# First coupling call: the update of x by GpSimd in eight sums for each tile, in place of one long sum by VectorE

### What does this kernel compute?

```python
def _L0_ffn_ref(x, ...):
    gf = _global_net(x.mean(axis=1, keepdims=True), ...)
    out = x
    for _ in range(3):
        tf = _coupling_net(out, ...)          # 4 matmuls, gelu, sigmoid
        combined = 0.7 * gf + 0.3 * tf
        coupling = 0.1 + adaptive_range * (combined - 0.5) * 2.0
        out = out + coupling * _twist(out)    # twist: [p_r, -p_i, -o_r, o_i]
    return out

x = x + 0.5 * _L0_ffn_ref(_layernorm(x), ...)   # first coupling call ("a")
x = x + _L0_attn_ref(_layernorm(x), ...)
x = x + 0.5 * _L0_ffn_ref(_layernorm(x), ...)   # second coupling call ("b")
x = x + 0.5 * _L1_ffn_ref(_layernorm(x), ...)
x = x + _L1_attn_ref(_layernorm(x), ...)
x = x + 0.5 * _L1_ffn_ref(_layernorm(x), ...)
```

### What was edited?

In the first call (`call == "a"`) the sum x + m1, one VectorE instruction over 128 x 4096 in f32 for each tile, is taken out of VectorE's program and put into GpSimd's as eight instructions over 128 x 512 each (`pool_x`). GpSimd waits for the last part of m1 (`upw`), and for tile 3 for the reload of x. The last of the eight raises a new semaphore, `xupa`, and all that waited for `xup` of call a now waits for `xupa`. The four calls of `pool_x` are placed among the DMA issues of GpSimd. The second call is as it was.

```diff
--- before.py
+++ after.py
@@ -159,7 +159,7 @@
 SIGS = ["mats", "vec", "eps", "x0", "x0b", "x0c", "x0d", "x1", "x2", "x3", "xre", "cn1", "cn1b", "cn2", "cn3", "w4", "gcl",
         "lncast", "lnmean", "lnmu", "lnsq", "lnsqf", "lnE2", "lnsa", "lnvar", "lnrs", "lnsub", "lnu",
         "gacc", "gx", "gmm", "gh", "gs", "tg", "coef", "nu", "l1", "y", "h1", "l2", "h2", "l3", "h3", "z", "tz", "c",
-        "cw", "mixw", "mix", "upw", "xup", "wv0", "wv0b", "wo0", "wm0",
+        "cw", "mixw", "mix", "upw", "xadd", "xupa", "xup", "wv0", "wv0b", "wo0", "wm0",
         "qa0", "qa1", "qa2", "qd0", "qd1", "qd2", "qd3", "qsa", "qsd", "qsum", "qmm", "qthr",
         "qp0", "qp1", "qp2", "qp3", "qlt", "qout", "qst0", "qst1",
         "mg", "mev", "vg", "vev", "qg", "qev", "qsq", "qn", "qmax", "qb", "qneg", "sc", "exp", "msk", "sm", "rl",
@@ -417,6 +417,16 @@
         for i, v in ((0, 1e-5), (3, 50 * LN2), (4, math.log(0.5)), (5, math.log(1.02)), (6, math.log(1.03 / 8))):
             G.memset(sb["scal"][:, i:i + 1], v).then_inc(*s["eps"].up(i))
 
+    def pool_x(self, t):
+        s, G, sb = self.s, self.G, self.sb
+        G.wait_ge(*s["upw"].ge("a", t, 5))
+        if t == 3:
+            G.wait_ge(*s["xre"].ge())
+        m1 = sb[f"Y{t % 2}a"]
+        for c in range(8):
+            xc = sb["x"][:, t, c, :]
+            G.tensor_tensor(xc, xc, m1[:, c, :], ALU.add).then_inc(*(s["xupa"].up("a", t) if c == 7 else s["xadd"].up(t, c)))
+
     def pool_ffn0(self, call):
         s, G, sb = self.s, self.G, self.sb
         if call == "a":
@@ -433,16 +443,20 @@
         if call == "b":
             return
         G.dma_start(sb["w4r"], self.wsrc("cn_w4r")).then_inc(*s["w4"].dma())
+        self.pool_x(0)
+        self.pool_x(1)
         G.wait_ge(*s["qsd"].ge(31))
         G.dma_start(sb["wo0"], self.wsrc("l0wo")).then_inc(*s["wo0"].dma())
         G.wait_ge(*s["qsa"].ge(31))
         G.dma_start(sb["wvT1"], self.wsrc("l0wvT")[:, :, 0:768]).then_inc(*s["wv0"].dma())
+        self.pool_x(2)
         G.wait_ge(*s["wv0"].ge())
         G.wait_ge(*s["l1"].ge("a", 63))
         G.dma_start(sb["wvT2"], self.wsrc("l0wvT")[:, :, 768:1024]).then_inc(*s["wv0b"].dma())
         G.dma_start(sb["wqT"], self.wsrc("l0wqT")).then_inc(*s["wm0"].dma("q"))
-        G.wait_ge(*s["xup"].ge("a", 1))
+        G.wait_ge(*s["xupa"].ge("a", 1))
         G.dma_start(sb["wkT"], self.wsrc("l0wkT")).then_inc(*s["wm0"].dma("k"))
+        self.pool_x(3)
 
     def sp_ffn0(self, call):
         s, Q, sb = self.s, self.Q, self.sb
@@ -755,7 +769,7 @@
                 V.wait_ge(*s["xup"].ge("b", 2))
             return self.dve_fc("a", 0, g)
         if g == 0 and t >= 2:
-            V.wait_ge(*s["xup"].ge(call, t - 2))
+            V.wait_ge(*s["xup" if call == "b" else "xupa"].ge(call, t - 2))
         V.wait_ge(*s["l1"].ge(call, n))
         dst = sb[f"Y{t % 2}" + call][:, g, :] if n < 64 else sb["wvo"][:, g // 2, g % 2 * 512:g % 2 * 512 + 512]
         V.tensor_copy(dst, self.bank(n % 3)).then_inc(*s["y"].up(call, n))
@@ -834,7 +848,7 @@
                     V.wait_ge(*s["xup"].ge("b", 0))
                     self.ln_cast(("fa", 0), x[:, 0], u[:, 0])
                 if call == "a" and y == 11:
-                    V.wait_ge(*s["xup"].ge("a", 2))
+                    V.wait_ge(*s["xupa"].ge("a", 2))
                     self.ln_cast(("p", 2), x[:, 2], u[:, 2])
                 if y == 0:
                     self.dve_coef(call)
@@ -892,9 +906,9 @@
                     V.tensor_tensor(m1[:, 6:8, :], m1[:, 6:8, :], m2[:, 2:4, :], ALU.add).then_inc(*up.up(call, t, 5))
                     if call == "a" and t == 3:
                         self.ln_dve1(("p", 2), u[:, 2], 7)
-                        V.wait_ge(*s["xre"].ge())
-                    V.wait_ge(up.sem, up.n)
-                    V.tensor_tensor(xt, xt, m1, ALU.add).then_inc(*s["xup"].up(call, t))
+                    if call == "b":
+                        V.wait_ge(up.sem, up.n)
+                        V.tensor_tensor(xt, xt, m1, ALU.add).then_inc(*s["xup"].up(call, t))
 
 
 
@@ -1094,7 +1108,7 @@
                          AF.Identity).then_inc(*s["vev"].up(n))
 
         x = sb["x"]
-        S.wait_ge(*s["xup"].ge("a", 2))
+        S.wait_ge(*s["xupa"].ge("a", 2))
         self.ln_act1a(("p", 2), x[:, 2], 7, ("a", 3))
         for n in range(3):
             mev(n)
@@ -1103,7 +1117,7 @@
             mev(n)
         self.ln_act2(("p", 2))
         mev(8)
-        S.wait_ge(*s["xup"].ge("a", 3))
+        S.wait_ge(*s["xupa"].ge("a", 3))
         self.ln_act1a(("p", 3), x[:, 3], 7, ("p", 2))
         for n in range(9, 11):
             mev(n)
@@ -1159,7 +1173,7 @@
     def dve_attn0(self):
         s, V, sb = self.s, self.V, self.sb
         x, u, qt = sb["x"], sb["u"], sb["qt"]
-        V.wait_ge(*s["xup"].ge("a", 3))
+        V.wait_ge(*s["xupa"].ge("a", 3))
         self.ln_cast(("p", 3), x[:, 3], u[:, 3])
         self.ln_dve2(("p", 2), u[:, 2])
         V.wait_ge(*s["qmm"].ge())
```

### Where does the old version spend its time?

How to read it: one execution, slowest core, us unless ns; L and a number is a source line. 1 busy time by engine, 2 the same in 40 slices (tenths; PEclk the granted TensorE clock), 3 DMA queues, 4 the chain that set the end, 5 groups by cost and what they waited for, 6 DMA issues and landing times.

```text
span 2483.6 us, 34508 instructions; the slowest of 8 cores (2450.8 to 2483.6 us)
## 1 busy us (share of the span) xinstructions
PE 2288.5 (92%) x11454; PEld 968.4 (39%) x11454; DVE 1558.9 (63%) x2447; ACT 1285.4 (52%) x1947; POOL 21.8 (1%) x33
## 2 busy tenths in 40 slices
PE   5888799989799988999999988898989989999999
PEld 1333344444344433544444422332332234444444
DVE  4588666687556678585958556464432257667683
ACT  4866445423375556262625224567788855445360
POOL 1000000000000000000000000000000000000000
PEclk9999899999899999999999989899999999999999
DMA  9466752758320021000302340111030040000000
GB/s 218 112 193 190 133 119 72 213 142 202 68 28 1 1 68 57 17 35 1 68 34 35 80 94 1 44 68 35 1 103 1 1 136 1 34 1 35 1 35 34
DMA packets 83960, 168.40 MB, mean 68 GB/s; under 512 B 5200, under 2 KB 32080, under 8 KB 83792
## 3 DMA queue, kind: packets, MB, share of 16 engines
q1 hardware_dynamic: 64080, 139.79, 18.5%
q0 software_dynamic: 19712, 26.41, 7.3%
HBM read 165.34 MB, written 27.26 MB: 78 GB/s over the span
## 4 chain that ended last, share of the span: by engine, by line
PE 74%; DVE 8%; ACT 6%; DMA 6%; issue 5%; DVEq 0%; ACTq 0%; SPq 0%; POOL 0%; POOLq 0%
PE ps L1331 18%; PE ps L1305 17%; PE ps L621 4%; PE ps L1590 4%; PE ps L490 4%; PE ps L1747 3%; PE ps L1763 3%; PE ps L1625 2%; PE ps L1769 2%; PE ps L1009 2%; PE ps L1587 2%; PE ps L1057 2%; ACT p L1825 2%; PE ps L965 2%; PE ps L633 1%
## 5 line engine op out<-in xcount | busy, mean ns | idle before, releaser
L1331 PE MATMUL ps<-h,wpr 128*128 128x512 bf16 x2048 | 449.4, 380 | 0.0
L1825 ACT ACTIVATE p<-ps,neg 128x1024 bf16<-128x1024 f32 (+1 forms) x320 | 295.5, 983 | 91.2 <-PE ps L1747 90.5
L1331 PEld LDWEIGHTS ps<-h,wpr 128*128 128x128 fp8e4 x2048 | 200.7, 98 | 242.4 <-issue 1.9
L1305 PE MATMUL ps<-u,wfcB 128*128 128x512 bf16 x1024 | 224.2, 381 | 5.2 <-ACT h L1363 5.2
L1305 PE MATMUL ps<-u,wfcA 128*128 128x512 bf16 x1024 | 224.3, 380 | 3.9 <-DMA wfcA<-wfcq 3.9
L1363 ACT ACTIVATE h<-ps 128x512 bf16<-128x512 f32 x256 | 152.4, 595 | 115.7 <-PE ps L1305 104.0
L621 PE MATMUL ps<-h,cn 128*128 128x512 bf16 x768 | 177.6, 388 | 16.3 <-ACT h L694 15.7
L1414 DVE TENSOR_TENSOR acc<-acc,h 128x512 f32<-128x512 f32 x248 | 171.1, 690 | 30.0 <-ACT h L1363 10.9
L1464 DVE SCALAR_TENSOR_TENSOR ft<-fmean,negc,ps 128x512 f32<-128x512 f32 x64 | 47.8, 748 | 212.3 <-PE ps L1331 187.5
L1419 DVE TENSOR_TENSOR acc<-acc,hsq 128x512 f32<-128x512 f32 x248 | 171.1, 690 | 0.7 <-issue 0.7
L1366 ACT ACTIVATE hsq<-h 128x512 bf16<-128x512 bf16 x256 | 161.2, 630 | 14.0 <-DVE acc L1419 6.0
(11 more groups left out here) (272 smaller groups left out, 3227.2 us busy)
## 6 DMA issues: line engine op xcount, KB each, us to landing
qaA<-wprT SPq DMA_DIRECT2D x32, 512.0 KB, 8.9
qaD<-wfcT SPq DMA_DIRECT2D x32, 512.0 KB, 9.1
qs<-wfcT SPq DMA_DIRECT2D x32, 512.0 KB, 5.2
qs<-wprT SPq DMA_DIRECT2D x32, 512.0 KB, 5.6
x<-xs_a SPq DMA_DIRECT2D x7, 2048.0 KB, 10.0
x<-xT SPq DMA_DIRECT2D x4, 2048.0 KB, 17.1
wpr<-wprq SPq DMA_DIRECT2D x2, 4096.0 KB, 16.5
xs_a<-x SPq DMA_DIRECT2D x4, 2048.0 KB, 7.3
```

Source lines behind the costliest of these rows:

```text
L1305: i = T.matmul(self.bank(self.fbank(call, t, m)), self.wfc(m)[:, c, :], sb["u"][:, self.fu(call, t), c, :], start=(c == 0), stop=(c == 7))
L1331: i = T.matmul(self.bank(self.fbank(call, t, 32 + m)), sb["wpr"][:, c, m * 128:m * 128 + 128], self.hx(c), start=(c == 0), stop=(c == 31))
L1825: S.activation(sb["p1"][:, i % 4, :, c0:], src[:, :, c0:], AF.Exp, bias=sb["neg1"][:, t, p:p + 1], scale=0.125).then_inc(*s["p1"].up(i))
```

### How fast was the old version?

| | us |
|---|---|
| median of 3 runs | 2604.63 |
| the three runs | 2470.02, 2604.63, 2608.45 |
| profiled execution, its own time | 2485.01 |
| its span, slowest core (the eight: 2450.8 to 2483.6) | 2483.6 |
| TensorE busy | 2288.5 (92%) |
| VectorE busy | 1558.9 (63%) |
| ScalarE busy | 1285.4 (52%) |
| GpSimd busy | 21.8 (1%) |
| chain that ended last | PE 74%, DVE 8%, ACT 6%, DMA 6%, issue 5% |

### What was predicted before the run?

GpSimd's sum time was bounded from VectorE's 4.42 us: 0 us lost at 4.4, about 22 at 13.3. Terms 3.3, 3.3, 0 and 1.7 sum to 8.3, less about 2: 6 us on 2470.02 makes 2476, range 2462 to 2620.

### What happened to the run time?

The edit hardly moved the run time (+0.25%).

| | before | after |
|---|---|---|
| median of 20 runs, us | 2469.93 | 2475.05 |
| ratio of the compared runs | | 1.0025, 95% interval [1.0018, 1.0032] |
| profiled execution, its span, us | 2485.01, 2483.6 | 2478.29, 2477.2 |
| VectorE busy, us | 1558.9 | 1541.7 |
| GpSimd busy, us | 21.8 | 58.6 |

The change costs 0.0025 x 2470 = 6.2 us (4.4 to 7.9). The two profiled executions stand the other way round, because one execution varies by more than that. Some runs take several per cent longer with a lower granted clock on some of the cores; the ratios compare only the others, and two of the first three runs of before (2604.63 and 2608.45) were of the longer kind.

What follows compares the result with a forecast made beforehand.

Steps and rivals of the forecast that it cites:

- the 1.7 us at tile 3: Tile 3: sums end near 372.5, cast of x near 374.8, where TensorE's mean started at 373.12; 1.7 us later.
- the 2 us taken off for a wait: Tile 2: some earlier delay may drown in TensorE's weight-DMA wait of 8.46 us; about 2 us subtracted.
- The main cause: VectorE's 17.7 us saved gains nothing: its first copy of tile t + 2 waits for the same update, now on GpSimd.
- Length of the sums: GpSimd's eight sums per tile: 8.8 us as centre, twice VectorE's 4.42; bounds 4.4 and 13.3.
- Tiles 0 and 1: End of each tile: coupling c starts 3.3 us later; mix, gelu and TensorE's next products move with it.
- Tile 2: TensorE waits 8.46 us for a weight DMA until 298.48, longer than the update lasts, so 0 us.
- The strongest rival: GpSimd's sums and VectorE's operations delay each other: updates about 20 us, some 15 per tile, 2530 us; slower by over 2%: 0.04.

### Why the prediction came near, and where it was wrong

Two terms of the forecast sum failed, the 1.7 us at tile 3 and the 2 us taken off for a wait; the mechanism that gives the loss was right.

**The main cause, and it was forecast.** Taking 17.7 us of work from VectorE was said to gain nothing, because the next copy on VectorE waits for the same update, and to lose what the sums take longer. Measured: the change costs 6.2 us (ratio 1.0025, 1.0018 to 1.0032), and the cause is that VectorE stands 9.0 us in front of the first copy of tiles 2 and 3, whose buffer GpSimd is still reading. TensorE stops for 2.8 us behind it, and the next input of ScalarE comes 3.97 us later than before, twice. With GpSimd's work unchanged and each copy waiting only for the sum of its own chunk, the ratio was 0.9995 (0.9983 to 1.0007). With tiles 0 and 1 back on VectorE it was 0.9995 (0.9981 to 1.0009). With GpSimd's work doubled it was 1.0189 (1.0153 to 1.0225), and each of the two delays grew by 8.9 us on nearly all cores, as much as the sums.

**Length of the sums: taken as 8.8 us, measured 9.34.** The centre was twice VectorE's 4.42. The Trainium skill, "GPSIMD Engine Reference", section "Elementwise — side-by-side cycle accounting", has 1.96 times for an f32 add of 2048 elements, by which an estimate of 8.7 us. The trace has 2.1 times, for eight short instructions against one long one, so it agrees nearly.

**Tiles 0 and 1: taken as 3.3 us each, measured 3.97.** The step was right: the operation c, which had only 0.5 us of slack, was to start as much later as the sums end later, and everything after it to move along. The size is 0.7 short: 0.54 is the length of the sums, and most of the rest the 0.16 us between their end (171.65) and the start of the copy (171.81).

**Tile 2: 0 forecast, 0 measured.** TensorE waits for the weight wvT in both kernels (8.46 and 8.71 us on the slowest cores). On those the sums are over before it lands. On two other cores they are not, and VectorE's copy of the first product waits for GpSimd, but TensorE's next group of products comes at the same distance (5.13 us against 5.14, 4.92 against 4.85).

**"Some of the earlier delay may drown in that wait", 2 us taken off: wrong.** That wait is TensorE's for the load of wvT. GpSimd issues it only after VectorE's last sum over the layer-1 weights, and this sum moved with the delay. Counted from the end of tile 0, on average over the eight cores, the load was issued at 105.3 us before and at 112.8 after: 7.4 later, the whole delay of the two tiles. TensorE's wait did go from 7.3 to 6.4 us on average, but because the load itself took 23.5 us in place of 24.2 from its issue to TensorE's first product. With the update of tiles 0 and 1 back on VectorE, and so no delay, the wait was 5.6, so a difference of this size is not the delay's. Here the wait for a DMA absorbed nothing, as its issue hung on the delayed chain.

**Tile 3: 1.7 us forecast, 0 measured.** The failed step is "the sums end near 372.5". I let them start where VectorE's long sum had started, 363.6. But VectorE got to it late, because its program has a step of the normalisation of tile 2 in front of it, for which it stood 3.50 us until TensorE was done; GpSimd began as soon as the reload of x landed, 13.85 us ahead of the product with which TensorE forms the mean of the next normalisation, that is 4.4 us earlier, counted back from the same product before (373.12 - 13.85 = 359.3). The cast was done 2.4 us before it was needed.

**The sum.** Forecast 3.3 + 3.3 + 1.7 - 2 = 6; measured 4.0 + 4.0 + 0 - 0 = 8 at the two places, 7.4 from the end of tile 0 to that of tile 2 in the profiled executions (mean of the cores, 120.6 to 128.0 us), and 6.2 by the times. The two failed terms have opposite signs, 1.7 too much and 2 taken off, and nearly cancel; the two delays were 0.7 short each, and the times show less than the two places add up to. So the 6 came near in part by luck. The difference between 7.4 and 6.2 lies inside the interval and is not explained.

**The number on record and its range.** 2476 was 6 us above 2470.02, the lowest of the three runs then known; measured 2475.05. Set against the median of those three, 2604.63, the same number reads as a gain of 5%, the wrong way, though the working says 6 us more; the base belonged beside the figure. The upper bound of 2620 covers the two first runs above 2600 and not the kernel; from the kernel alone the bounds were 0 to 22 us.

**The strongest rival, engines that hold each other up, so that an update takes about 20 us.** It was given 2530 us. In the changed kernel an update takes 9.3 us, and the rival costs next to nothing, as VectorE is idle during the sums; only the first sum, beside VectorE's two short operations, took 1.53 us in place of 1.14. Once the copies wait for single chunks it shows: operations of 0.69 us took 1.39 and 1.52, and in the one profile of that kernel 1.5 and 1.1 us of the two delays stayed on average.

### What carries over to other kernels?

Before moving an operation off a busy engine, look for what that engine does next: if it waits for the moved operation's result or for its buffer, the engine is not freed, it only waits, and for as long as the slower engine takes (here 9.0 us in place of 4.4 us of work). If the work must move, let each waiter ask for the piece it needs: a wait per chunk in place of one for the last of eight brought the loss of 6 us back in the times, but no gain. A wait that a profile puts down to the moved work (4.7 us here, at the cast) costs only if something on the chain waits behind it.

### What did the runs show of the hardware?

- A GpSimd sum of 128 x 512 in f32 took 1.14 us, eight in a row 8.9 to 9.3 us; VectorE's one sum of 128 x 4096 took 4.42.
- Beside GpSimd's sums VectorE's operations were held up, not slowed in proportion: a scalar operation of 0.41 us took 1.29 and ended 0.16 us after the last sum (238.27 against 238.11), products with two inputs took 1.39 and 1.52 in place of 0.69. The Trainium skill, "SBUF — State Buffer", section "Who interferes with whom", says that a VectorE instruction with two SBUF inputs contends with a GpSimd instruction that reads SBUF, and that a tensor_scalar can too. By that rule the forecast would have had such delays only where both engines work at once, and the trace agrees.
